# One exp over two score banks in a four-layer graph network on eight cores

### What does this kernel compute?

```
# layer 0
logits = einsum('bhqd,bhkd->bhqk', q, k) / sqrt(DK) + log(clip(adj, 1e-8))[:, None]
attn = softmax(logits, axis=-1)
x = layer_norm(x + einsum('bhqk,bhkd->bhqd', attn, v).reshape(b, n, d) @ Wo.T + bo)
# layer 2
scores = einsum('bihd,bjhd->bhij', Q, K) / sqrt(hd) + (a[:, :, None] + c[:, None, :] + b_g + log(adj + 1e-9))[:, None]
x = x + einsum('bhij,bjhd->bihd', softmax(scores), V)
# layers 1 and 3: fp = x @ W + b; x = x + softmax(leaky(q + k^T, masked by adj)) @ fp
```

### What does the change do?

Where four exps took one bank of 128x512 each, two exps now take two neighbouring banks of 128x1024 each. ScalarE's list keeps the steps for n = 0 and n = 2 at their places and drops those for n = 1 and n = 3. The counter that weighs wait on is raised by 2 when an exp ends, so its total is as before. All other lists are unchanged.

```
-        (0, "hi", "o0", 0), (0, "soft", "A", 0), (0, "soft", "A", 1), (0, "soft", "A", 2), (0, "soft", "A", 3),
+        (0, "hi", "o0", 0), (0, "soft", "A", 0), (0, "soft", "A", 2),
...
-        (4, "soft", "A", 1), (5, "v", "0", 0), (4, "soft", "A", 2), (7, "turn_x", "0", 0), (4, "soft", "A", 3),
+        (5, "v", "0", 0), (4, "soft", "A", 2), (7, "turn_x", "0", 0),
...
                     elif name == "soft":
                         act.wait_ge(filled[SCORE_BANKS[0]], fills.after(G, "scores_t", where, UNITS))
-                        act.activation(bank[SCORE_BANKS[n]][:, :], bank[SCORE_BANKS[n]][:, :], ACT.Exp, scale=-1.0
-                                       ).then_inc(exped[where], 1)
+                        pair = banks[:, SCORE_BANKS[n]:SCORE_BANKS[n] + 2, :]
+                        act.activation(pair, pair, ACT.Exp, scale=-1.0).then_inc(exped[where], 2)
```

### What did one profiled run look like?

One profiled execution on the slowest core, in us unless ns is written; L12 is line 12 of the kernel. 1 busy time (PEld: TensorE's weight loads), 2 busy tenths in 40 slices (PEclk: granted clock), 3 DMA queues, 4 the chain that ended last, 5 costly groups with the idle time before them and its releaser, 6 DMA issues.

```text
span 260.5 us, 8735 instructions; the slowest of 8 cores (253.1 to 260.5 us)
## 1 busy us (share of the span) xinstructions
PE 246.5 (95%) x3486; PEld 224.8 (86%) x3486; DVE 185.8 (71%) x399; ACT 165.0 (63%) x440; POOL 89.2 (34%) x111
## 2 busy tenths in 40 slices
PE   7899999999999999999999999999899899799983
PEld 7898989998989888999899798998788889788972
DVE  2464774667789877779887678864789756888452
ACT  3545444493939694668895676968947583647551
POOL 3411546755306350405050520725005052305330
PEclk9975999999999999999999999999999999999999
DMA  5894234521130401030101001011010112011302
GB/s 130 281 265 155 63 104 114 135 80 34 52 83 5 120 3 36 11 82 3 44 3 42 1 4 43 3 40 43 4 44 12 31 43 64 22 40 44 124 1 81
DMA packets 16888, 16.18 MB, mean 62 GB/s; under 512 B 2000, under 2 KB 12368, under 8 KB 16848
## 3 DMA queue, kind: packets, MB, share of 16 engines
q1 hardware_dynamic: 16848, 15.62, 20.4%
HBM read 9.33 MB, written 2.10 MB: 44 GB/s over the span
## 4 chain that ended last, share of the span: by engine, by line
PE 68%; DVE 13%; DMA 5%; ACT 5%; issue 4%; SPq 4%; DVEq 0%; ACTq 0%
PE banks L1098 12%; PE banks L1099 10%; PE banks L1100 10%; PE banks L1182 6%; PE banks L1218 5%; PE banks L1154 5%; PE banks L1304 4%; PE banks L1210 4%; DVE weights_B L1031 4%; SPq L599 3%; DMA scratch<-weights_dram 2%; PE banks L1229 2%; DMA inv_wide_B<-inv_B 2%; PE banks L1192 2%; PE banks L1292 1%
## 5 line engine op out<-in xcount | busy, mean ns | idle before, releaser
L739 ACT ACTIVATE banks<-banks 128x512 f32<-128x512 f32 x64 | 33.5, 584 | 16.4 <-PE banks L1192 16.1
L686 POOL TENSOR_TENSOR ot_lo<-inv_wide_A,ot_hi 128x512 fp32r<-128x512 f32 x8 | 10.4, 1299 | 42.1 <-ACT ot_hi L749 42.1
L680 POOL TENSOR_TENSOR scratch<-inv_wide_B,sum_t 128x512 f32<-128x512 f32 x8 | 10.2, 1275 | 41.5 <-DVE inv_wide_B L1041 30.9
L1003 DVE TENSOR_REDUCE banks<-banks 128x4 f32<-128x512 f32 x32 | 20.4, 686 | 5.0 <-PE banks L1166 5.0
L1031 DVE SCALAR_TENSOR_TENSOR weights_A<-adj_t,banks 128x512 f32<-128x512 f32 x32 | 19.9, 680 | 5.5 <-ACT banks L739 5.1
L1003 DVE TENSOR_REDUCE shift_cols_A<-banks 128x4 f32<-128x512 f32 x32 | 20.1, 679 | 2.6 <-PE banks L1154 2.5
L1031 DVE SCALAR_TENSOR_TENSOR weights_B<-adj_t,banks 128x512 f32<-128x512 f32 x32 | 20.2, 680 | 2.0 <-ACT banks L739 1.8
L1098 PE MATMUL banks<-w_hi_v,xt_hi 128*128 128x256 f32 (+1 forms) x64 | 20.0, 313 | 0.0
L1098 PE MATMUL banks<-xt_hi,w_hi_k 128*128 128x256 f32 x64 | 19.4, 303 | 0.6 <-DVE w_lo_k L868 0.6
L1098 PE MATMUL banks<-w_hi_f,xt_hi 128*128 128x258 f32 x64 | 19.3, 301 | 0.6 <-POOL xt_lo L660 0.4
L1098 PE MATMUL banks<-xt_hi,w_hi_q 128*128 128x256 f32 x64 | 19.0, 296 | 0.0
(11 more groups left out here) (181 smaller groups left out, 776.1 us busy)
## 6 DMA issues: line engine op xcount, KB each, us to landing
scratch<-weights_dram SPq DMA_DIRECT2D x11, 256.0 KB, 6.9
x_t<-x_t_dram SPq DMA_DIRECT2D x8, 256.0 KB, 2.8
x_in<-x_dram SPq DMA_DIRECT2D x8, 256.0 KB, 2.9
inv_wide_A<-inv_A SPq DMA_DIRECT2D x32, 64.0 KB, 2.0
inv_wide_B<-inv_B SPq DMA_DIRECT2D x32, 64.0 KB, 1.9
out_dram<-scratch SPq DMA_DIRECT2D x8, 256.0 KB, 2.0
adj<-adj_dram SPq DMA_DIRECT2D x8, 128.0 KB, 2.3
adj_t<-adj_t_dram SPq DMA_DIRECT2D x8, 128.0 KB, 7.2
```

Of the source, the lines that this page charges most:

```text
L739: act.activation(bank[SCORE_BANKS[n]][:, :], bank[SCORE_BANKS[n]][:, :], ACT.Exp, scale=-1.0).then_inc(exped[where], 1)
L1003: dve.tensor_reduce(to, bank[SCORE_BANKS[n]].rearrange("p (u m) -> p u m", u=UNITS), axis=AX.X, op=ALU.min).then_inc(maxed[where], 1)
```

### What were the times without the change?

| what | us |
|---|---|
| time, median of 3 runs (259.77 to 260.63) | 259.86 |
| time of the profiled execution | 262.25 |
| span of its slowest core, core 0 (the profile shown) | 260.5 |
| spans of cores 1 to 7 | 253.1 to 257.6 |
| TensorE matmul busy | 246.5 (95%) |
| VectorE busy | 185.8 (71%) |
| ScalarE busy | 165.0 (63%) |
| the 64 exps, sum of durations | 33.5 |

### Faster or slower?

The edit cost 1.2% of the run time.

The kernel with paired exps takes 263.72 us (median of 6 runs, 261.83 to 284.77) where the kernel before, run beside it, takes 260.34 us (259.77 to 261.56). The ratio is 1.0119 with a 95% interval of 1.0071 to 1.0166, so it is slower by 1.8 to 4.3 us. The run of 284.77 us was disturbed on one die; all ratios here leave such runs out. The profiled execution took 262.71 us, and its slowest core, core 5, shows a span of 260.9 us. The slowest cores of the two profiled executions are only 0.4 us apart, but the medians of their eight spans are 255.2 and 258.5 us.

A forecast was written before the change was run, and what follows sets the result against it. TensorE was taken to bound the kernel, busy 246.5 of 260.5 us. Delays of 0.8 us and half of 0.8 us made +1.2 us, less 0.2 for earlier evictions: 260.9 us, with 8 chances in 10 for 259.2 to 262.4.

The forecast's parts named there:

- the first mechanism: In each group, the first weigh waits for both banks of the paired exp and starts about 0.4 us later.
- What the wide exp costs and saves: On ScalarE, an exp of 1024 columns takes about 1.0 us; a group needs some 1.9 us instead of 2.05.
- The late weigh train: VectorE's four weighs, about 0.62 us each, start 0.4 us late and make nothing up.
- Where it reaches TensorE: Delay goes plainly to TensorE at 209 and 234 us, +0.8 us; at 116 and 147 us, half of 0.8 us.
- earlier evictions: Evictions behind the shorter ScalarE exp trains start earlier, a credit of 0.2 us against the +1.2 us.
- The tail: The exp at 234 us, on the chain to TensorE, hands its 0.4 us delay on to the end.

### Why was the prediction wrong?

The forecast was slower, by 1.0 us, to 260.9 us, with 262.4 us as the upper end. Measured, the change costs 1.2% (0.7 to 1.7%), some 3 us. The direction and the first mechanism were right, but one term of the sum was far too small.

**What the wide exp costs and saves: right.** An exp of 1024 columns was put at about 1.0 us and a group's exps at 1.9 us instead of 2.05. The trace has 1007 ns on average, and 1.93 us for two back to back. By the Trainium skill, "ScalarE: Activation LUTs", section "What ACT_TABLE_LOAD costs", an ACTIVATE takes 0.833 ns more for each further element of a partition's row, which makes an estimate of 427 ns for 512 more columns; the trace agrees, with 1007 - 584 = 423 ns.

**The late weigh train: right, a little small.** The prediction let the first weigh (VectorE's product of a bank with the adjacency) start 0.4 us later, and VectorE's four weighs make up none of it. Where exp and weigh start as soon as they may, the weigh starts 0.48 us later: 0.42 us from the longer exp, and 0.06 us because the exp itself started later after the last matmul (0.62 for 0.56 us after the start of the shift matmuls, the last into the four banks). In 5 of 16 groups the train came 0.37 to 0.49 us late and TensorE still took up the denominators within 0.05 us of its old time, so the delay was lost in slack, as the prediction assumed for most groups.

**Where it reaches TensorE: partly misplaced.** The prediction counted 0.4 us at 209 and 234 us into the span, and half of 0.4 at 116 and 147 us. TensorE's denominators came later by 0.49 us at 209, 0.48 at 234, 0.23 at 147 and 0.04 at 116 us; a place it had not listed, the next group of layer 2 at about 162 us, gave 0.24. These add up to 1.48 us against 1.2, so this term was nearly right. The 0.2 us credited to earlier evictions was not to be seen: no stretch that the change moved alike on all cores grew shorter. In the tail earlier ScalarE work even did harm, as the next paragraph shows.

**The tail: the step that failed.** The prediction handed the delay at 234 us on to the end one for one, as 0.4 us. The stretch from the last shift matmuls to the end grew from 26.79 to 28.33 us, by 1.54. Right behind the last weighs stands VectorE's leaky step of layer 3 (the minimum of x and 0.01 x over its scores), with its inputs in SBUF, and close by GpSimd subtracts two SBUF tiles. In the kernel before, the leaky step started 0.43 us ahead of that subtraction and took 0.42 us. A delay of 0.48 us is more than this lead, and the subtraction, which waits for ScalarE's work behind the exps, starts 0.05 us earlier after the shift matmuls: the leaky step now starts 0.10 us behind the subtraction, takes 1.45 us, and the softmax of layer 3 behind it waits. **The main cause of the measured loss is this: the first weigh's wait for a second bank, 0.48 us where it counts, plus 1.03 us more in the tail because it tips a VectorE step behind a GpSimd step that shuts it out.** Making GpSimd wait for the leaky step, and nothing else, brought the stretch from 28.33 to 27.30 us with the weighs as late as in the paired kernel. Pairing the exps of the last group alone brought the stretch to 28.36 us, and unpairing them alone brought it back to 26.80.

By the Trainium skill, "SBUF — State Buffer", section "Who interferes with whom", a VectorE instruction with two SBUF inputs contends with a GpSimd instruction that reads SBUF, the shared ports are an exclusive lock, and the order of issue decides which of the two is blocked. The trace agrees where GpSimd starts first: in the kernel before, 21 leaky steps on the eight cores started 0.10 to 0.59 us behind a GpSimd subtraction, took 0.97 to 1.45 us, and ended 0.28 or 0.29 us after it, whatever the distance. For the other order the tail shows little, as the two steps overlap there by at most 0.14 us and GpSimd's subtraction takes 1.27 to 1.29 us either way; in layer 1 a GpSimd subtraction that started 0.19 us into a leaky step of 0.42 us took 1.39 us, against a median of 1.29.

**Whether the wide exp is bad in itself: no.** With single exps for the first two banks and a pair for the last two, the time was 1.0010 of the kernel before (0.9969 to 1.0052), the last stretch 26.92 us, and the leaky step 0.42 us.

The stretches that moved alike on all cores account for 2.72 us. The measured loss is 1.8 to 4.3 us; what lies beyond is within the scatter of the runs, to which the lowered clock at the start belongs, and was not taken apart further. The collision could have been forecast: the trace of the kernel before has the leaky step at 0.40 to 0.52 us in most places, but on every core at 0.97 to 1.45 us in two or three, where a GpSimd subtraction had started first; and it shows the lead of 0.43 us.

### What carries over to other kernels?

Merging instructions on a producer saves its fixed cost but delays the first result; where the consumer is the slower one and waits for that first piece, merge only pieces that are needed later. Before adding a delay to an engine, look at what stands next on it and at whose start it is ordered by a margin alone: here a lead of 0.43 us lost to a delay of 0.48 us cost another 1.03 us. An instruction with two clearly different durations in the same profile, as 0.42 and 0.97 to 1.45 us here, can mark such a place.

### What was not expected of the hardware?

The same VectorE instruction on 128x256 fp32 with both inputs in SBUF took 0.42 us or 1.45 us, by whether it started 0.28 to 0.43 us ahead of a GpSimd subtraction or 0.10 us behind it. In the latter case it ended 0.28 us after the subtraction. Not every GpSimd step does this: behind one of 0.70 us on 128x2 elements, which had started 0.06 to 0.13 us earlier, the leaky step of layer 1 took 0.42 or 0.43 us in the kernels before and after.

Another leaky step, in the group before the last of layer 2, goes with a scatter of its own. In the profiled execution of the kernel before, it took 0.97 to 1.18 us on five cores and 0.42 or 0.43 us on three, and the stretch between the shift matmuls around it took 13.98 to 14.00 us on the five and 12.30 to 12.61 us on the three. Both lengths occur in most of the kernels run here. This was only read from traces, not isolated, but it is of the size of the effects in question, which is why the stretches told more than the times.
